# Two rotary products moved from GpSimd to VectorE in the query and key passes

## The edit

The first two products of the rotation, `m1` and `m2`, go from GpSimd to VectorE. The waits on GpSimd's semaphore become waits on VectorE's own, or fall away. The order of VectorE's other operations and all loads stay.

```diff
         e1 = V(lambda v: v.tensor_copy(qef[:, :], pp[ppb][:, 0:1024:2]),
                waits=[(s_pe, mm_cnt)])
         e2 = V(lambda v: v.tensor_copy(qof[:, :], pp[ppb][:, 1:1024:2]))
-        m1 = P(lambda g: g.tensor_tensor(pa_[:, :], qef[:, :], ctab[tb][:, :], op=ALU.mult),
+        m1 = V(lambda v: v.tensor_tensor(pa_[:, :], qef[:, :], ctab[tb][:, :], op=ALU.mult),
                waits=[(s_dve, e1), (s_ld, tab_cnt)])
-        m2 = P(lambda g: g.tensor_tensor(pb_[:, :], qof[:, :], stab[tb][:, :], op=ALU.mult),
+        m2 = V(lambda v: v.tensor_tensor(pb_[:, :], qof[:, :], stab[tb][:, :], op=ALU.mult),
                waits=[(s_dve, e2)])
         o1 = V(lambda v: v.tensor_tensor(ropeo[ppb][:, 0:1024:2], pa_[:, :], pb_[:, :],
                                          op=ALU.subtract),
-               waits=[(s_pool, m2), (s_pe, last_ropeo_read[ppb])])
+               waits=[(s_dve, m2), (s_pe, last_ropeo_read[ppb])])
         m3 = V(lambda v: v.tensor_tensor(pa_[:, :], qef[:, :], stab[tb][:, :], op=ALU.mult),
-               waits=[(s_pool, m2), (s_dve, o1)])
+               waits=[(s_dve, o1)])
...
             DMA("sync", ctab[0][:, :], cD[t * 128:(t + 1) * 128, :], s_ld,
-                waits=[(s_pool, last_tab_pool[0]), (s_dve, last_tab_dve[0])])
+                waits=[(s_dve, max(last_tab_pool[0], last_tab_dve[0]))])
```

More of the change, by code:

```diff
@@ L234, in layernorm_stat @@
                                                 accum_out=stat[:, 1:2]),
-               waits=[(s_pool, last_rope_pool)])
+               waits=[(s_dve, last_rope_pool)])
         t2 = V(lambda v: v.scalar_tensor_tensor(qef[:, :], xb[:, 512:1024], 1.0,
@@ L436, in build_program @@
     sqv = [_sqv0, pa_]
-    c_rp_final = s_pool.count
+    c_rp_final = s_dve.count
     cg0 = V(lambda v: v.memset(gmax[:, :], 0.0))
@@ L468, in thunk @@
                        waits=[(s_pe, sq_free[bk]), (s_act, c_qk_act),
-                              (s_pool, c_rp_final)])
+                              (s_dve, c_rp_final)])
                 mm = T(lambda t: t.matmul(psN[bk][0:1, :], onescol[:, :], sqv[bk][:, :],
```

## The computation

```python
x = x + attn(layernorm(x), Wq, Wk, Wv, Wo, ...)     # x: (4, 4096, 1024) f32
x = x + ffn(layernorm(x), gate_w, w0, b0, w1, b1)
# in attn:
q = (x @ Wq).reshape(b, s, 2 * H, hd)               # H = 16, hd = 32
k = (x @ Wk).reshape(b, s, 2 * H, hd)
q = rope(q).transpose(0, 2, 1, 3) * scaling
k = rope(k).transpose(0, 2, 1, 3)
# rope, on even columns q0 and odd columns q1:
out = jnp.stack([q0 * cos - q1 * sin, q0 * sin + q1 * cos], axis=-1)
```

## The kernel as it stood

| what | before |
|---|---|
| time, median of 2 runs | 4278.74 us (4273.92 to 4283.55) |
| the profiled execution's own time | 4258.1 us |
| its span on the slowest core | 4256.6 us |
| PE / ACT / DVE / POOL busy | 3120.2 / 2531.8 / 1134.1 / 179.0 us |
| DVE busy from 400 to 500 us (in the key pass) | 73.35 us |
| POOL busy from 400 to 500 us | 31.28 us |
| PE / ACT busy from 400 to 500 us | 58.83 / 33.13 us |
| granted TensorE clock from 400 to 500 us | 0.85 |

### Profiler output for the unedited kernel

How to read it: one execution, slowest core, us unless ns; L and a number is a source line. 1 busy time by engine, 2 the same in 40 slices (tenths; PEclk the granted TensorE clock), 3 DMA queues, 4 the chain that set the end, 5 groups by cost and what they waited for, 6 DMA issues and landing times.

```text
span 4256.6 us, 48481 instructions; the slowest of 8 cores (4230.6 to 4256.6 us)
## 1 busy us (share of the span) xinstructions
PE 3120.2 (73%) x16039; PEld 937.7 (22%) x16100; DVE 1134.1 (27%) x2191; ACT 2531.8 (59%) x3462; POOL 179.0 (4%) x212
## 2 busy tenths in 40 slices
PE   2626537798888888788888887888888888715598
PEld 1313212211112212222222222222222222103332
DVE  3747745611111111111111111111111111126622
ACT  1313320177777877878778787787877878702211
POOL 0212320000000000000000000000000000000000
PEclk9868879967778988989889898898988989857799
DMA  2233332100000000000000000000000000023201
GB/s 83 72 94 104 109 88 52 35 1 2 3 2 2 3 2 2 3 2 3 2 2 3 2 2 3 2 3 2 2 3 2 3 2 2 3 80 95 65 35 45
DMA packets 96042, 108.20 MB, mean 25 GB/s; under 512 B 57780, under 2 KB 70198, under 8 KB 95800
## 3 DMA queue, kind: packets, MB, share of 16 engines
q1 hardware_dynamic: 88888, 84.11, 6.7%
q0 software_dynamic: 6912, 20.98, 1.8%
HBM read 84.09 MB, written 20.97 MB: 25 GB/s over the span
## 4 chain that ended last, share of the span: by engine, by line
PE 46%; ACT 25%; issue 10%; DVE 9%; DMA 7%; POOL 2%; ACTq 1%; DVEq 0%; SPq 0%; POOLq 0%
ACT pt L702 24%; PE psA L680 11%; PE psS L667 10%; PE psZ L690 7%; PE pp L292 3%; PE psE L1051 3%; PE psZ L609 2%; PE psE L1056 2%; PE psZ L621 2%; PE psXO L857 1%; POOL pb_ L306 1%; DVE stat L231 1%; DMA wst<-wo 1%; PE psS L672 1%; DVE ropeo L308 1%
## 5 line engine op out<-in xcount | busy, mean ns | idle before, releaser
L702 ACT ACTIVATE pt<-psS,mneg_bc 128x1024 bf16<-128x1024 f32 x2048 | 2197.3, 1111 | 627.9 <-PE psS L672 623.8
L680 PE MATMUL psA<-pt,Vtm 128*64 128x512 bf16 x1984 | 872.1, 440 | 469.9 <-ACT pt L702 430.7
L685 PE MATMUL psA<-pt,Vtm 128*64 128x512 bf16 x1984 | 911.1, 459 | 0.0
L694 PE MATMUL psZ<-pt,ones64b_s 128*64 128x512 bf16 x1984 | 874.1, 441 | 0.0
L667 PE MATMUL psS<-Qfm,Kfm 32*128 32x512 bf16 x2048 | 871.3, 431 | 1.5 <-DVE Lmat L563 1.5
L690 PE MATMUL psZ<-pt,ones64b_s 128*64 128x512 bf16 x1984 | 872.0, 440 | 0.0
L672 PE MATMUL psS<-Qfm,Kfm 32*128 32x512 bf16 x2048 | 871.5, 431 | 0.0
L680 PEld LDWEIGHTS psA<-pt,Vtm 128*64 128x64 bf16 x1984 | 220.6, 111 | 1082.4 <-issue 1082.4
L601 DVE RECIPROCAL zrbuf<-psZ 128x512 f32<-128x512 f32 x64 | 214.9, 3357 | 885.2 <-PE psZ L722 885.2
L667 PEld LDWEIGHTS psS<-Qfm,Kfm 32*128 32x128 bf16 x2048 | 184.3, 92 | 1077.1 <-issue 1077.1
L292 PE MATMUL pp<-wbuf,hfmb 128*128 128x512 bf16 x1245 | 342.3, 436 | 53.3 <-DMA hfmb<-hfm_s 41.4
(11 more groups left out here) (144 smaller groups left out, 2332.8 us busy)
## 6 DMA issues: line engine op xcount, KB each, us to landing
xbuf<-x SPq DMA_DIRECT2D x32, 512.0 KB
xbuf<-xq SPq DMA_DIRECT2D x16, 512.0 KB
hfm_s<-hfmb POOLq DMA_DIRECT2D x32, 256.0 KB, 3.2
hfmb<-hfm_s SPq DMA_DIRECT2D x32, 256.0 KB
xqb<-xq SPq DMA_DIRECT2D x16, 512.0 KB
wst<-w SPq DMA_DIRECT2D x32, 256.0 KB
out<-ybuf POOLq DMA_DIRECT2D x16, 512.0 KB, 2.9
ctab<-cosk SPq DMA_DIRECT2D x32, 128.0 KB
```

Of the source, the lines that this page charges most:

```text
L680: T(lambda t, jj=jj, pm=pm, d=d, aset=aset: t.matmul(psA[aset][0:64, :], Vtm[:, jj * D + d * 64: jj * D + d * 64 + 64], pt[:, pm * 1024: p ...
L685: T(lambda t, jj=jj, pm=pm, d=d, aset=aset: t.matmul(psA[aset][64:128, :], Vtm[:, jj * D + d * 64: jj * D + d * 64 + 64], pt[:, pm * 1024 ...
L694: prog.op("tensor", lambda t, jj=jj, pm=pm, aset=aset: t.matmul(psZ[aset][64:128, :], ones64b[:, :], pt[:, pm * 1024 + 512: pm * 1024 + 1024],
L702: A(lambda sc, p=p: sc.activation(pt[:, p * 1024: p * 1024 + 1024], psS[:, p * 1024: p * 1024 + 1024], AF.Exp, bias=mneg_bc[:, 0:1], scale ...
```

## Measured

The kernel now needs 1.6% less time.

The changed kernel takes 4199.2 us (median of 9 runs, 4191.59 to 4206.51), the kernel before 4270.65 us (median of 8, 4250.18 to 4283.55). The ratio is 0.984, with a 95% interval of 0.9819 to 0.9862: 1.6% faster, or 59 to 77 us of 4270.65.

The account below looks back on a forecast made before the run. The prediction took VectorE to set the pace in the query and key passes. Saving 1.11 us in each of 48 tiles, 53 us, from 4278.74 us gave about 4224 us, with a range of 4198 to 4250.

Parts of the forecast that it names:

- The main cause: Query and key passes: VectorE's wait for two GpSimd products goes away, 1.11 us a tile, 53 us in all.
- The size of the term: Rotation in both passes: subtraction starts at 505.51 instead of 506.62 us, 1.11 us a tile, 53 us over 48 tiles.
- The rival's condition: Both passes: late tables, not GpSimd, set each tile; the wait stays and two products add 40 us, giving 4319 us.

## Afterwards

### Why the prediction was right, and what it left out

**The main cause held.** The forecast was 4224 us, 1.3% faster, in a range of 4198 to 4250; the kernel took 4199.2 us, ratio 0.984 (0.9819 to 0.9862). It is faster because two GpSimd products of 1.14 us, one after the other, no longer stand between VectorE's copies and its subtraction. From the start of the second copy to the subtraction it was 2.66 us and is 1.46 us. Summed over the 48 tiles that stretch fell by 59.5 us (151.1 to 91.6, mean of the eight cores), and both passes together by 56.5 us (519.5 to 463.0). With the second product alone put back on GpSimd, the subtraction came 2.14 us after the copy's start, with a wait of 1.13 us, and the passes took 492.0 us.

**The size of the term was a little short.** The prediction took 1.11 us a tile, 53 us in all: it let the first new product start when the second copy ended, and then counted 0.77 us for the two products and 0.10 us for VectorE to pass its own semaphore. In the trace the first product starts 0.08 us before the copy's recorded end (468.84 against 468.24 + 0.68); the products take 0.75 us and the hand-over 0.11 us. So the term was 1.20 us. The last tiles of the passes were expected to gain slightly more, and did: on the slowest cores the last three of each pass gained 1.55 us each on average.

**The rest of the measured gain is not shown to be the change's, and the median only just stayed within the range.** 4199.2 us lies 1.2 us above its lower bound; that it does is luck, as the kernel before alone gave medians of 4261.31, 4270.65 and 4278.33 us in three sets of runs. It is 79.5 us below 4278.74 us, the median of two runs from which the forecast took its 53 us, and 71.5 us below the 4270.65 us that eight runs gave. These are times of the slowest core. The mean of the eight cores was 4247.2 us over eleven runs of the kernel before and 4185.8 us over ten of the changed one, 61.4 us less. In the profiles it fell by 61.1 us (4244.4 to 4183.3), of which 56.5 lie in the passes and 3.4 behind the first value tile, where no instruction differs. Over those eleven runs the slowest core lay on average 14.4 us above the mean of the eight, and over the ten 12.7; in the two profiled runs it was 12.2 and 6.8. The mean granted clock was 0.851 over the eleven runs and 0.855 over the ten; whether the change lets the later stages run at a slightly higher clock stays open.

**The rival's condition held only in part.** The strongest way to end slower was that late cosine and sine tables set each tile, so that the two products would come on top, 4319 us. VectorE did wait for the sine table after the change, but 21.9 us in ten tiles; 38 of 48 tiles didn't wait for it at all (slowest core). And those waits were mostly there before, within the 118.5 us that VectorE waited for GpSimd: the steady 1.97 us a tile make 94.6 of them.

**What the prediction didn't see.** It read the cost as a wait that a semaphore imposes. That was enough here, because before the change VectorE stood idle through most of GpSimd's work. It would have misjudged neighbouring designs, though not the one with the second product alone put back, which waits as the sum says. With the first product alone put back on GpSimd, started early enough to be nearly hidden, the sum of start, length and release said 4 us more than the changed kernel; the passes took 20.0 us more (483.0), because VectorE's own product beside it took 0.87 instead of 0.42 us. With both products on VectorE, and two products of the same shape a tile added on GpSimd that nobody waits for, the kernel took 4285.04 us, 1.0063 of the kernel before (1.0034 to 1.0092). With one such idle product a tile the passes took 489.5 us when it ran beside the rotation and 470.9 us when it ran beside the normalization and the row sum, against 463.0 us without it. So a gain needs GpSimd's products off the rotation, not only VectorE's wait for them removed. The Trainium skill's page "SBUF — State Buffer", section "Who interferes with whom", states that a VectorE instruction with two SBUF inputs contends with a GpSimd instruction that reads SBUF, and that one with at most one SBUF input, outside the 2-port modes, doesn't; these runs agree, with 1.13 against 0.41 us for the product, and 0.68 us for the copy from PSUM and 1.2 us for the row sum as before. Beside the normalization, with one tensor input, a GpSimd product took 1.49 instead of 1.14 us; whether the normalization runs in such a mode, no run here shows.

### What to carry to other kernels

Before work is handed to GpSimd to spare VectorE, compare what VectorE does in the meantime: here two products of 1.14 us each replaced two of 0.42 us, and VectorE waited for them or was held by them. Splitting the pair, one product on each engine, paid less than moving both: with the first on GpSimd VectorE's own product was held until GpSimd's was done (20.0 us more in the passes), with the second VectorE waited for it (29.0 us more). If GpSimd must work, start it beside VectorE operations with one SBUF input; in the two passes the same product then cost 7.9 us over 48 tiles instead of 26.5. The whole time of that kernel rose by more than these 7.9 us, and the rest stays open.

### What the runs showed of the hardware

- Contention between GpSimd and VectorE shows in the trace as a long operation, not as a wait: a 128x512 bf16 product on VectorE took 0.87, 1.13 or 1.37 us beside a GpSimd product that had started first, against 0.41 or 0.42 us alone, and ended 0.28 or 0.29 us after it in the tiles shown. Where nobody waits for GpSimd's products, the list of VectorE's waits doesn't name GpSimd at all.
- It goes both ways. Beside VectorE's normalization (0.80 us, unchanged), which had started first, GpSimd's product took 1.49 instead of 1.14 us. With the first product alone on GpSimd, the same pair of products shows both orders: where GpSimd's started first, it kept its 1.14 us and VectorE's took 0.87; where VectorE's started 0.04 us earlier, it took 0.43 us and GpSimd's 1.40. The Trainium skill's page "SBUF — State Buffer", section "Who interferes with whom", says that the order of issue decides who blocks; these cases agree with that. One doesn't show it: a GpSimd product that started 0.12 us before a VectorE product ended still took 1.14 us.
- Only the engine's own records told this. The whole times of the kernels with the first or the second product put back, 4229.76 and 4231.98 us, are nearly the same, and the reasons are different: in one a held VectorE product of 0.87 us, in the other a wait of 1.13 us.
